# A gated attention + routed MLP kernel: VectorE adds four odd diagonals to the even ones ahead of TensorE's sums, with weights fetched from memory and a new order

## The edit

- **Adds.** In chunks 1 to 7 the diagonals 1, 3, 5 and 7 are no longer summed by TensorE. DVE adds each of them into the even diagonal before it (one float32 add in SBUF, of the odd diagonal's size), and TensorE sums the even one afterwards. So a chunk has 12 sums in place of 16. In DVE's list the add of diagonal g stands behind the values of diagonal g+1; the sum of diagonal g-1 waits for it. Chunk 0 keeps 16 sums.
- **Weights.** `w13` in SBUF is gone. The experts' w1 and w3 are copied from memory to memory at the start (`wall`), and every fetch reads `wall`; the shared expert's weights stay in SBUF. The first shared matmul no longer waits for the routed up-weights.
- **Rings.** `pv` 4 to 6 buffers, `wq` 6 to 8, `yr` 4 to 6.
- **Start.** x and context of a chunk have a semaphore each: the statistics wait for x alone, the first product for the context.
- **Order.** New durations, urgencies (`URG`) and tolerances (`AHEAD`) in the planner. On PE the order of urgency stays the same. On SP rows go first and results last (before: results first, fetches last). On POOL 1/std goes first, then scatters, then gathers (before: inv2, scatter, gather, inv1). On ACT the routing chain is first (before: behind xrT, yr and sil). On DVE the values come before the chain (before: the chain before the values), and the statistics of layernorm 1 near the end (before: first).

```diff
-    XG, YR, WR, XN, XO, PR, PV = 4, 4, 6, 3, 4, 3, 4
+    XG, YR, WR, XN, XO, XT, PR, PV = 4, 6, 8, 3, 4, 1, 3, 6
+    ADDED = [[g for g in range(1, 8, 2)] if c > 0 else [] for c in range(CHUNKS)]
+    SUMMED = [[g for g in range(NH) if g not in some] for some in ADDED]
...
-        URG = {("sp", "load"): 4.7, ("sp", "result"): 3.4, ("sp", "fetch"): 6.2, ("sp", "rows"): 6.0, ("sp", "store"): 5.8,
-               ("dve", "ln1a"): -0.9, ("dve", "scores"): 4.6, ("dve", "values"): 4, ("dve", "sum"): 4.5, ("dve", "chain"): 2, ("dve", "eo"): 0, ("dve", "xo"): 1, ("dve", "mix"): 0.7,
-               ("pool", "inv1"): 5.7, ("pool", "inv2"): 0, ("pool", "scatter"): 2, ("pool", "gather"): 3,
-               ("act", "ln1b"): 5.5, ("act", "exp"): 4.5, ("act", "chain"): 4.1, ("act", "again"): 5, ("act", "sil"): 2.6, ("act", "xrT"): 1.1, ("act", "yr"): 2.5,
-               ("pe", "sums"): 1.2, ("pe", "chain"): 0.0, ("pe", "turn"): 2, ("pe", "upR"): 4.4, ("pe", "upS"): 3, ("pe", "down"): 2.5}
+        URG = {("sp", "load"): 5.1, ("sp", "result"): 5.7, ("sp", "fetch"): 5.5, ("sp", "rows"): 0.5, ("sp", "store"): 4.5,
+               ("dve", "ln1a"): 5.8, ("dve", "scores"): 6.8, ("dve", "values"): 1.9, ("dve", "sum"): 4.0, ("dve", "chain"): 5.0, ("dve", "eo"): -1.0, ("dve", "xo"): 2.2, ("dve", "mix"): 4.4,
+               ("pool", "inv1"): 1.3, ("pool", "inv2"): -0.8, ("pool", "scatter"): 2.5, ("pool", "gather"): 5.8,
+               ("act", "ln1b"): 4.8, ("act", "exp"): 4.9, ("act", "chain"): -0.3, ("act", "again"): 5.4, ("act", "sil"): 3.2, ("act", "xrT"): 2.8, ("act", "yr"): 2.3,
+               ("pe", "sums"): 3.1, ("pe", "chain"): 2.0, ("pe", "turn"): 4.0, ("pe", "upR"): 6.6, ("pe", "upS"): 6.3, ("pe", "down"): 6.1}
...
+                for a in (g - 1, g) if g == NH - 1 else (g - 1,):
+                    if a in ADDED[c]:
+                        put("dve", "values", ("add", c, a), diagonal(c, a), waits(("pv", c, a)))
+                if g in SUMMED[c]:
+                    put("pe", "sums", ("SUM", c, g), ...
+                        waits(("add", c, g + 1) if g + 1 in ADDED[c] else ("pv", c, g), ...
...
-                sp.dma_start(wq[:, b % WR], w13[:, bass.ds(expert, 1)].rearrange("p e h -> p (e h)"))\
+                sp.dma_start(wq[:, b % WR], wall[bass.ds(expert, 1)].rearrange("e p h -> p (e h)"))\
...
-            sp.dma_start(w13[:, 0:E, 0:H], w1.rearrange("e d h -> d e h")).then_inc(s["w"], 16)
-            sp.dma_start(w13[:, 0:E, H:2 * H], w3.rearrange("e d h -> d e h")).then_inc(s["w"], 16)
+            sp.dma_start(wall[:, :, 0:H], w1).then_inc(s["wall"], 16)
+            sp.dma_start(wall[:, :, H:2 * H], w3).then_inc(s["wall"], 16)
...
+            def add(m, g):
+                n = TILE[m]
+                dve.wait_ge(s["pv"], NH * m + g + 1)
+                into = tiled(diag(pv, PV, m, g - 1), n)[:, :, HD:]
+                nc.vector.tensor_tensor(into, into, tiled(diag(pv, PV, m, g), n), ALU.add).then_inc(s["add"], 1)
...
-                pe.wait_ge(s["pv"], NH * m + g + 1)
+                if g + 1 in ADDED[m]:
+                    pe.wait_ge(s["add"], adds_to(m, g + 1))
+                else:
+                    pe.wait_ge(s["pv"], NH * m + g + 1)
```

More of the change, by code:

```diff
@@ L93, in planned @@
         ends, free, order, seq = {}, {}, {}, []
+        free["sp"] = 12.
         streams = {}
@@ L118, in planned, with after @@
             put("act", "exp", ("exp", c), share_of(c, 2.7, 1.6), waits(("sub", c, 1)))
+            def after(c, g):
+                return ("add", c, g) if g in ADDED[c] else ("SUM", c, g)
             for g in range(NH):
@@ L168, in planned @@
         for b, (u, r) in enumerate(BLOCKS):
[L169 removed]
+            put("sp", "fetch", ("fetch", b), 1.2,
                 waits(("pos", u)) + (waits(("upR", RPAIR[BLOCKS[b - WR]])) if b >= WR else []))
@@ L223, in planned @@
                     c = SPAIRS[i][0]
-                    put("dve", "xo", ("xo", i), .48, waits(("down", n)) + ([(("result", c - XO), 3.5)] if c >= XO else []))
+                    put("dve", "xo", ("xo", i), .43, waits(("down", n)) + ([(("result", c - XO), 3.5)] if c >= XO else []))
             elif key[0] == "down":
@@ L358, in gated_attention_moe @@
         COUNT = ps_o[:, (T + TT) * E:(T + TT) * E + E]
-        names = ("small w cst ident0 ident gates tanh rwt rwtc fill0 fill1 in0 in1 stats0 stats1 inv rstd shift0 "
-                 "shift1 xn0 xn1 qk scatter_pause gather_pause score mx sub exp sum rs pv o att x1 xnt xntc xnc logit "
+        names = ("small w wall cst ident0 ident gates tanh rwt rwtc fill0 fill1 in0 in1 ct0 ct1 stats0 stats1 inv rstd shift0 "
+                 "shift1 xn0 xn1 qk scatter_pause gather_pause score mx sub exp sum rs pv o att x1 add xnt xntc xnc logit "
                  "route d th share mask rank pos posi tab sc0 sc1 gu sil eo y xt turned yev sh mix out halves").split()
@@ L783, in _ @@
                     attend(*unit)
+                elif unit[0] == "add":
+                    add(*unit[1:])
                 elif unit[0] == "eo":
@@ L909, in logit @@
                 for t in range(TILE[c]):
-                    last = nc.tensor.matmul(LOGIT[:, t], xnT[:, t], rwT[:], start=True, stop=True)
+                    last = nc.tensor.matmul(LOGIT[:, t], xnT[:, c % XT, t], rwT[:], start=True, stop=True)
                 last.then_inc(s["logit"], 1)
@@ L983, in down, with warm @@
                 last.then_inc(s["y"], 1)
+            def warm(count):
+                for _ in range(count):
+                    nc.tensor.matmul(ps_r[:, 0:P], ident[:], ident[:], start=True, stop=True)
             for unit in ORDER["pe"]:
+                if unit in WARM:
+                    warm(WARM[unit])
                 if unit[0] == "SUM":
```

117 lines of the change are left out of this document (65 added, 52 removed).

## What the kernel has to compute

```python
qh, kh, vh = (a.reshape(B, S, 16, 8) for a in (layernorm(x), ctx, ctx))
scores = einsum('bsqd,bskd->bsqk', qh, kh) / sqrt(8)        # 16 x 16 per token, k <= q kept
out = einsum('bsqk,bskd->bsqd', softmax(masked(scores)), vh)
x = x + tanh(g_xattn) * out
xf = layernorm(x)
logits = xf @ router_w.T + bias;  rw, sel = top_k(logits, 2);  cw = softmax of rw, spread over 8 experts
moe = sum over the 2 experts e of cw[e] * (silu(xf @ w1[e]) * (xf @ w3[e])) @ w2[e]   # 128 -> 256 -> 128
x = x + tanh(g_ffn) * (moe + the same with the shared weights sw1, sw3, sw2)
```

## Where the time went without the edit

| | us |
|---|---|
| median of 3 runs | 698.47 (697.36 to 700.69) |
| the profiled execution, its own time | 700.65 |
| its span | 698.9 |

### Profiler output for the unedited kernel

The page is one execution under the profiler, slowest core; times in us unless marked ns, Lnnn a source line. Parts: engine busy times, 40 slices in busy tenths (PEclk is TensorE's granted clock), DMA queues, the critical chain, the costliest instruction groups (busy, mean ns, idle before and its releaser), DMA issues.

```text
span 698.9 us, 12743 instructions
## 1 busy us (share of the span) xinstructions
PE 538.8 (77%) x3737; PEld 470.6 (67%) x3737; DVE 487.2 (70%) x971; ACT 271.9 (39%) x658; POOL 416.6 (60%) x466
## 2 busy tenths in 40 slices
PE   0028377799889987999799859999999997888910
PEld 0005363697788786868697749689969897878810
DVE  2999878898988895899599956999874531111211
ACT  2020540285166324732556027417416543444310
POOL 4100438325645788478878884568866866764444
PEclk9999587999999998999999988999999999999975
DMA  7940121561285338634867285228645878897721
GB/s 248 200 49 0 61 72 68 164 215 65 69 269 145 132 106 232 203 82 152 210 180 231 44 247 153 67 96 229 152 152 191 188 205 262 243 251 232 243 83 64
DMA packets 109456, 109.30 MB, mean 156 GB/s; under 512 B 10312, under 2 KB 80208, under 8 KB 109392
## 3 DMA queue, kind: packets, MB, share of 16 engines
q1 hardware_dynamic: 90160, 91.64, 42.1%
q0 software_dynamic: 18944, 16.86, 12.5%
q10 hardware_dynamic: 288, 0.00, 0.0%
HBM read 32.48 MB, written 27.75 MB: 86 GB/s over the span
## 4 chain that ended last, share of the span: by engine, by line
PE 28%; POOL 26%; DVE 13%; issue 10%; SPq 10%; DMA 7%; ACT 4%; POOLq 0%; ACTq 0%; DVEq 0%
POOL rows_in L543 12%; PE ps_g L954 9%; POOL xo L575 8%; PE ps_y L981 8%; PE ps_g L941 5%; DMA xr<-rows_in 4%; SPq L405 3%; SPq L409 3%; PE ps_o L897 3%; DVE prod L625 3%; DVE pv L652 3%; DVE sc L630 3%; SPq L425 2%; POOL pv L567 2%; ACT xn L810 2%
## 5 line engine op out<-in xcount | busy, mean ns | idle before, releaser
L954 PE MATMUL ps_g<-xrT,wq 128*128 128x128 f32 x1472 | 185.9, 281 | 5.0 <-DMA wq<-w 3.7
L755 DVE TENSOR_TENSOR eo<-sil,ps_g 128x512 f32<-128x512 f32 (+1 forms) x128 | 85.1, 667 | 142.4 <-PE ps_y L981 82.1
L543 POOL DMA_INDIRECT rows_in<-xn,idx x128 | 160.0, 1250 | 40.7 <-issue 40.7
L954 PEld LDWEIGHTS ps_g<-xrT,wq 128*128 128x128 f32 x1472 | 177.5, 197 | 7.2 <-issue 6.8
L897 PE MATMUL ps_o<-pv,ident 128*128 128x320 f32 (+15 forms) x512 | 134.4, 417 | 57.2 <-DVE pv L652 57.1
L575 POOL DMA_INDIRECT xo<-rows_out,idx x96 | 153.4, 1598 | 29.2 <-issue 28.2
L897 PEld LDWEIGHTS ps_o<-pv,ident 128*128 128x128 f32 x512 | 86.5, 194 | 102.5 <-issue 71.2
L981 PE MATMUL ps_y<-w2s,eo 128*128 (+1 forms) x992 | 139.1, 284 | 7.1 <-DVE eo L755 2.2
L981 PEld LDWEIGHTS ps_y<-w2s,eo 128*128 128x128 f32 x992 | 125.3, 196 | 13.7 <-issue 8.1
L848 ACT ACTIVATE sil<-ps_g 128x512 f32<-128x512 f32 (+1 forms) x128 | 74.5, 585 | 93.0 <-PE ps_g L954 61.0
L865 ACT ACTIVATE yr<-ps_y,xr 128x128 f32<-128x128 f32 x184 | 57.9, 364 | 127.3 <-PE ps_y L981 126.9
(11 more groups left out here) (86 smaller groups left out, 386.5 us busy)
## 6 DMA issues: line engine op xcount, KB each, us to landing
wq<-w SPq DMA_DIRECT2D x184, 256.0 KB, 2.4
rows_out<-yr SPq DMA_DIRECT2D x88, 128.0 KB
xr<-rows_in SPq DMA_DIRECT2D x40, 258.0 KB, 4.5
xt<-in_x SPq DMA_DIRECT2D x8, 512.0 KB, 4.3
ct<-in_ctx SPq DMA_DIRECT2D x8, 512.0 KB, 5.8
out<-xo SPq DMA_DIRECT2D x8, 512.0 KB, 3.7
rows_in<-empty SPq DMA_DIRECT2D x2, 1483.5 KB, 20.6
w<-in_L_ffn_w SPq DMA_DIRECT2D x2, 1024.0 KB, 11.5
```

The source lines that it names most:

```text
L543: pool.indirect_dma_start(rows_in[u % RI], bass.IndirectOffsetOnAxis(ap=idx[:, u % 3, k * TT + t:k * TT + t + 1], axis=0), xn2[:, c % XN, ...
L755: nc.vector.tensor_tensor(eo[:, n % 2, :, 0:w], sil[:, n % 2, :, 0:w], ps_g[n % 2][:, 1, :, 0:w], ALU.mult).then_inc(s["eo"], 1)
L954: last = nc.tensor.matmul(ps_g[n % 2][:, q // HC, q % HC, a * P:(a + 1) * P], wq[:, b % WR, q * P:(q + 1) * P], xrT[:, i % 3, a * P:(a + 1 ...
```

## Measured

Faster: a run takes 5.7% less time than it did.

| | before | after |
|---|---|---|
| median, us | 699.26 (697.36 to 700.69) | 666.84 (658.54 to 679.76) |
| the profiled execution / its span, us | 700.65 / 698.9 | 659.36 / 657.5 |
| ratio after / before | | 0.943 [0.938, 0.947] |

The changed kernel's executions differ more than those of before (in all, 654 to 680 us); the ratio leaves the disturbed ones out, and the profiled execution is an undisturbed one. By this ratio the time fell by 40 us.

What follows compares the result with a forecast made beforehand. DVE and PE together were taken to bound attention, and a backlog of routed work the rest. From the 698.9 us span: -3 start, +13 attention, -37 tail gave 672, or 671.5 on the median's scale; range 648 to 703.

Steps and rivals of the forecast that it cites:

- Start, 3 us: Statistics of chunk 0 wait for x alone instead of the context's landing: 0 to 4 us gained, 3 taken.
- Sums taken from PE, 40 us: Four diagonals fewer for PE to sum, 5.7 us a chunk, 40 us in seven chunks, room for 14 pairs of routed blocks.
- Adds, 26 us: Four adds on DVE cost about 3.7 us a chunk, 26 us in all, within the attention stretch; 24 to 30 possible.
- Attention stretch, 469 us with DVE at 90%: From att 0 to att 7, 423 us of DVE work at a 90% share: 13 us longer than 456.1.
- Backlog, 46 blocks left: Routed up-multiply blocks remaining after att of chunk 7: 46 in place of 72, as 26 move into the attention stretch.
- Tail, 137 us: After att 7: shortest chain 130 us plus 7 of POOL delay, 137 in place of 174, so -37.
- the 17 us in front of scatter 7: Set 7's scatters begin 17 us after their positions, behind the gather of chunk 4; 7 us were expected to remain.
- Deeper rings, 0: DVE waits only 3.2 us for a free pv buffer, so rings and moved order cost 0, within 5 us.
- Fetches from memory, 0: 184 weight fetches may land 0 to 2 us later each; eight buffers cover it, else 16 us at most.
- SP's slower pace: In a backlog SP needs 3.6 us a pair against PE's 2.90; should the ring run dry, 6 us more, 678.
- Rival 2, sums that start late: PE's first sum starts 3.4 us later a chunk, 24 us in all if unfilled; up to 717 us; chance 0.13.
- Rival 4, POOL held by the adds: DVE's two-input adds lengthen POOL's scatters and gathers, holding the tail 10 us or more: 682 to 686; chance 0.08.

Runs made afterwards that it cites:

- run 3: Changed kernel, same lists, but DVE skips the 28 adds and PE sums the odd diagonals right behind the even ones: 652.8 us, ratio 0.930.
- the second run: The changed kernel itself, unaltered, timed again beside the follow-up kernels as their yardstick: 659.0 us, ratio 0.938.
- run 4: Changed kernel with each add replaced by an equally long one-input reduction on DVE, odd diagonals missing from the sums: 645.1 us, ratio 0.921.
- run 9: Changed kernel's lists without adds, weights fetched from SBUF, pv and yr at four buffers; eight wq buffers and split start kept: 665.8 us, ratio 0.950.
- run 11: Kernel before the change with the gathers of the second expert's rows left out: 674.9 us, ratio 0.963.
- run 8: Changed kernel, same lists, no adds (PE sums all 16 diagonals), pv and yr at four buffers, weights still from memory: 665.8 us, ratio 0.950.
- run 6: Changed kernel with the experts' up-weights kept in SBUF and fetched from there, all else as changed: 673.1 us, ratio 0.960.
- run 1: Changed kernel without the adds, lists planned again by the same numbers, each result store waiting for the one before: 738.7 us, ratio 1.055.
- run 2: Changed kernel with adds, rings and memory fetches, but lists planned with the old durations, urgencies and tolerances: 682.4 us, ratio 0.973.
- run 5: Changed kernel with only DVE's list altered, softmax sums and two score units moved between the adds in chunks 1 to 7: 679.2 us, ratio 0.968.
- run 7: Changed kernel, same lists, with pv and yr back at four buffers and wq still at eight: 663.1 us, ratio 0.945.

## Looking back

### Why the prediction was right, and where it was not

The forecast was 671.5 us; the median is 666.8, the profiled execution 659.4. Its span was forecast at 672 and is 657.5; nearly all of the difference lies in the tail. Sign and range held, and the other terms came out close, but not for the reasons given, and in the attention stretch two errors cancelled: that is luck.

- *Start, 3 us:* the statistics begin at 6.29 us, not 9.19, 2.9 earlier, on x alone. Right.
- *Sums taken from PE, 40 us:* PE is 39 us less busy, but that it comes so close is chance: under the same lists the sums make 27 us (526.6 in run 3, 499.6 after), and the lists the rest. And taking them away is worth nothing, by run 3. There PE does 25 us more in the stretch (420.90 for 396.24), and the stretch is shorter.
- *Adds, 26 us:* 28 adds of 1148, 1016, 887 and 748 ns, 26.5 us. Right.
- *Attention stretch, 469 us with DVE at 90%:* 470.8 us with 419.44 us of DVE, 89.1%. Right in the numbers (at 90% its own 423 us give 470). The reason, that the relieved PE lets DVE wait less for silu but not enough, failed: that wait went from 39.3 to 35.6 us (24.9 in the second run), and PE's at the transposes from 25.1 to 26.8. In run 4 DVE is as busy, 419.65 us, and the stretch is 456.9 us, 92%, only 0.8 longer than before. So the 13 us put down to a fuller DVE were not there, and 11 to 14 us of held scatters (467.7 and 470.8 us against 456.9), which stood in no term, took their place. With PE summing everything (run 3) the stretch is 464.2.
- *Backlog, 46 blocks left:* 47. Right, and by run 9, with the same 376 matmuls left, this is the list's doing: 33 of the 40 us come without adds, without deeper pv and yr rings, without memory fetches. My account had PE's 40 us buy room for these blocks. They find room in a PE that sums all 16 diagonals.
- *Tail, 137 us:* 122.6. The term that was mis-sized. From `att` to positions 24.4 us, not 30.1; scatters 3 us after, not 7; up-multiplies of set 7 from 590.8 to 625.6, 35 for 37; the end 31.9 for 34.8: together 15. I took the old list's chain for the shortest there is; under the new list these four links were shorter, and only from the first scatter to the first up-multiply did it stay as long (28.6 us for 28.3). That the 17 us in front of scatter 7 came from the gather of chunk 4 was half the story: run 11 shows the backlog itself keeping the scatters back, since a set's rows go to the memory of the set two before it and wait until PE has transposed that one's.
- *Deeper rings, 0:* the step that failed most plainly. The 3.2 us wait for `pv` was that of the old list. Under the new one, with four buffers and no adds, it is 58.4 us, and two buffers more in each of the two rings are worth 13 us.
- *Fetches from memory, 0:* 184 transfers landed in 3.8 us at the median, 1.4 later than before; PE shows no wait for them. SP's slower pace thus made no difference: the eight buffers never ran dry. The Trainium skill says that the time to start a DMA is usually small relative to the DMA itself (DMA: Bandwidth & Descriptors, section Issuing engines are not separate DMA queues). The trace agrees, with 0.34 us of issue for each of these fetches; the prediction had set the rule against SP's and PE's paces, of which it says nothing. Runs 8 and 9 give the same time from either source. That SP's issue doesn't depend on the source was wrong in the good direction: two fetches take 1.45 us of SP, not 1.71. Why run 6, with adds and deep rings, lost 10 us stays open.

```profile
603.11 1.45 SPq L436 DMA_DIRECT2D wq<-wall  x2
```

- *Rival 2, sums that start late:* the delay is real and of the size given. In chunk 1 the sums begin 4.49 us after the first multiply (103.77), where 4.6 was forecast; in run 3, where the first sum needs one multiply, 1.36 us after it (105.12):

```profile
108.26 5.99 PE L941 MATMUL ps_o<-pv,ident 128*128 128x512 f32 x7 [8.92 <-DVE pv L693]
106.48 7.75 PE L937 MATMUL ps_o<-pv,ident 128*128 128x512 f32 x11 [4.87 <-DVE pv L682]
```

  In the other six chunks the list had put work into the gap (waits of 1.3 us in all). Not a loss.
- *Rival 4, POOL held by the adds,* at 0.08 and 10 to 14 us: the mechanism is real, and by run 4 its price is 14 us, though in the attention stretch and not in the tail, where scatter 7 was not late. It should have been a term of the sum and not a rival, since nothing in the trace excluded it. The Trainium skill (SBUF — State Buffer, section Who interferes with whom) says that a DVE instruction with two SBUF inputs contends with a GpSimd instruction that reads SBUF and that a reduction never contends; the 1422 ns of the changed kernel and the 1259 of run 4 agree. The same section infers that the preparation of a DMA on GpSimd isn't touched by such work; the scatter of 8.37 us says otherwise, and the measurement decides. Whether it is the second input or the fewer floats written that frees POOL in run 4 wasn't told apart.

So: -3 and a short tail were right, and +14 was right by luck. That the adds carry the gain was wrong: they cost 14 us through POOL (run 4) and give back 8 of it by relieving the `pv` ring (645.1 in run 4, 652.8 in run 3), and the new lists pay for the rest. What exactly in a list makes it good I can't say: runs 1, 2 and 5 change it by urgencies, durations or a few moves and lose 20 to 80 us, by a backlog in run 1 and by a slow attention in the others.

### What to carry to other kernels

Price an edit and the schedule that comes with it apart: keep the lists fixed, let one engine pass over the units in question, and only then believe in the edit. A wait read in a trace belongs to the order in which it was read; that a ring is deep enough under the old list says nothing of the new one. Where work moves to an engine, ask whom its operands hold up, and weigh total length of stage and tail together: here a stretch 15 us longer went with a tail 51 us shorter.

### What the runs showed of the hardware

- A scatter of GpSimd took 0.96 us in the tail, where DVE does little, 6.36 us beside a run of six multiplies (run 3, below) and 8.37 us beside multiplies and adds; a reduction between the multiplies cut it to 3.76. The adding gathers stayed at 1.60 us in the mean, before and after; by the timelines only about one in seven ran beside multiplies or adds, so whether these hold gathers too isn't shown.

```profile
105.12 5.89 DVE L682 TENSOR_TENSOR pv<-ct,ex 128x1024 f32<-128x1024 f32 x6
105.48 6.36 POOL L570 DMA_INDIRECT rows_in<-xn,idx  x1 [0.30 <-issue]
```

- PE's mean granted clock in the attention stretch was 0.92 in the changed kernel and 0.96 in run 3, which has 25 us more for PE to do there. That less work for PE lowers the clock isn't shown: run 7 has the changed kernel's 2841 matmuls in the stretch at 0.96. At these like clocks the sums left out make PE 34.5 us less busy in the stretch (424.51 us in run 8 at 0.95, 389.99 in run 7), and 24.7 with the deep rings, where the clocks differ (420.90 in run 3, 396.24 after).
- A fetch of 256 KB from memory costs SP less than one out of SBUF (1.45 and 1.71 us for two), though it lands 1.4 us later.
